# Order of work in the second attention pass, four slots in the last normalisation, and second ranks in pieces of 256 columns

## The edit

Three parts. (1) The second ranks: the mask (`tensor_scalar`) and the masked copy (`copy_predicated`) over 1024 columns are each issued as four instructions of 256 columns; the scan is not divided. (2) The last normalisation uses four slots in place of two for the normalised tile and for the PSUM banks, and `gt` runs two tiles behind the transposes in place of one. (3) In the second attention pass DVE's order within an iteration becomes sum_parts, logits of group n+1, selections of n+2, messages of n+1; before it was sum_parts, selections of n+2, and then logits and messages of n+1 together. The four transposed selections get four PSUM banks in place of two, and PE no longer waits for ACT's copies within a group.

```diff
+        turned = (0, 1, 6, 7)
...
+            pieces = [bass.ds(i * (J2 // 4), J2 // 4) for i in range(4)]
+
+            def member_of(i, h):
+                for w in pieces:
+                    v.tensor_scalar(members2[i % 3][:, w], hi[:, w], iota_r[:, col(h)], None, ALU.is_equal)
+
+            def take_rank(i):
+                for w in pieces:
+                    v.copy_predicated(rank[:, w], members2[i % 3][:, w], scans2[i % 2][:, w])
+
             with dve.Fori(0, NT // SEVEN, 1) as c:
-                v.tensor_scalar(members2[0], hi, iota_r[:, col(c * SEVEN)], None, ALU.is_equal)
+                member_of(0, c * SEVEN)
                 dve.drain()
                 for i in range(SEVEN):
                     if i:
-                        v.copy_predicated(rank, members2[(i - 1) % 3], scans2[(i - 1) % 2])
+                        take_rank(i - 1)
                     v.tensor_tensor_scan(scans2[i % 2], on, members2[i % 3], off[:, col(c * SEVEN + i)],
                                          ALU.mult, ALU.add)
...
-            ln_scalar(act, 3)
+            root_scalar(act, "ln", sm[:, 2, 0:NT], sm[:, 0, 0:NT], 4)
+            for t in range(NT):
+                act.wait_ge(S("ln_turned"), 3 * NT + t + 1)
+                a.copy(xtile(t), pb[t % 4][:, 0:D]).then_inc(S("ln_xt"), 1)
...
             for t in range(NT):
                 pe.wait_ge(S("ln_normed"), 3 * NT + t + 1)
+                if t > 3:
+                    pe.wait_ge(S("ln_xt"), 3 * NT + t - 3)
+                for h in range(2):
+                    m = te_.transpose(pb[t % 4][:, h * P:h * P + P], fin_slots[t % 4][:, h * P:h * P + P], ident[:, :])
+                m.then_inc(S("ln_turned"), 1)
                 if t > 1:
-                    pe.wait_ge(S("ln_xt"), 3 * NT + t - 1)
-                for h in range(2):
-                    m = te_.transpose(pb[t % 2][:, h * P:h * P + P], xn[:, t % 2, h * P:h * P + P], ident[:, :])
-                m.then_inc(S("ln_turned"), 1)
-                if t:
-                    gt(t - 1)
+                    gt(t - 2)
...
             def turn(n, b):
                 pe.wait_ge(S("gb_sel"), n + 1)
                 for g in range(NG):
-                    if g >= 2:
-                        pe.wait_ge(S("gb_selT"), n * NG + (g - 1))
                     for c in range(GRP):
-                        m = te_.transpose(pb[g % 2][:, :].bitcast(BF16)[:, c * P:c * P + P],
+                        m = te_.transpose(pb[turned[g]][:, :].bitcast(BF16)[:, c * P:c * P + P],
...
             with dve.Fori(1, NIT2 // 2 - 1, 1) as q:
                 for b in range(2):
                     n = q * 2 + b
                     sum_parts(n - 1, 1 - b)
+                    logits(n + 1, 1 - b, q + b)
                     select(n + 2, b, n + 3)
-                    messages(n + 1, 1 - b, q + b)
+                    messages(n + 1, 1 - b)
...
             selT(0)
             selT(1)
+            weights(0)
             with act.Fori(0, NIT2 - 2, 1) as n:
-                weights(n)
+                weights(n + 1)
                 selT(n + 2)
```

More of the change, by code:

```diff
@@ L525, in bin_second @@
                     if i + 1 < SEVEN:
-                        v.tensor_scalar(members2[(i + 1) % 3], hi, iota_r[:, col(c * SEVEN + i + 1)], None,
-                                        ALU.is_equal)
+                        member_of(i + 1, c * SEVEN + i + 1)
                     dve.drain()
-                v.copy_predicated(rank, members2[(SEVEN - 1) % 3], scans2[(SEVEN - 1) % 2])
+                take_rank(SEVEN - 1)
                 dve.drain()
@@ L1140, in selT @@
                     a.copy(a_selT[:, g * GRP:g * GRP + GRP, :].rearrange("p s n -> p (s n)"),
-                           pb[g % 2][:, :].bitcast(BF16)[:, 0:GRP * P]).then_inc(S("gb_selT"), 1)
+                           pb[turned[g]][:, :].bitcast(BF16)[:, 0:GRP * P]).then_inc(S("gb_selT"), 1)
             def weights(n):
@@ L1147, in _ @@
             selT(1)
+            weights(0)
             with act.Fori(0, NIT2 - 2, 1) as n:
-                weights(n)
+                weights(n + 1)
                 selT(n + 2)
-            weights(NIT2 - 2)
             weights(NIT2 - 1)
@@ L1398, in gt @@
                 pe.wait_ge(S("ln_xt"), 3 * NT + t + 1)
-                if t > 1:
-                    pe.wait_ge(S("gt_dve"), t - 1)
+                if t > 3:
+                    pe.wait_ge(S("gt_dve"), t - 3)
                 for h in range(2):
-                    m = te_.matmul(pb[2 + t % 2][:, 0:16], xt[:, t, h, :], a_wg[:, h, :], start=(h == 0), stop=(h == 1))
+                    m = te_.matmul(pb[4 + t % 4][:, 0:16], xt[:, t, h, :], a_wg[:, h, :], start=(h == 0), stop=(h == 1))
                 m.then_inc(S("gt_mm"), 1)
@@ L1405, in _ @@
                 pe.wait_ge(S("ln_normed"), 3 * NT + t + 1)
-                if t > 1:
-                    pe.wait_ge(S("ln_xt"), 3 * NT + t - 1)
-                for h in range(2):
-                    m = te_.transpose(pb[t % 2][:, h * P:h * P + P], xn[:, t % 2, h * P:h * P + P], ident[:, :])
-                m.then_inc(S("ln_turned"), 1)
-                if t:
-                    gt(t - 1)
+                if t > 3:
+                    pe.wait_ge(S("ln_xt"), 3 * NT + t - 3)
+                for h in range(2):
+                    m = te_.transpose(pb[t % 4][:, h * P:h * P + P], fin_slots[t % 4][:, h * P:h * P + P], ident[:, :])
+                m.then_inc(S("ln_turned"), 1)
+                if t > 1:
+                    gt(t - 2)
+            gt(NT - 2)
             gt(NT - 1)
@@ L1877, in gt_row @@
                 dve.wait_ge(S("gt_mm"), t + 1)
-                v.tensor_copy(a_rows[:, t, 0:16], pb[2 + t % 2][:, 0:16]).then_inc(S("gt_dve"), 1)
+                v.tensor_copy(a_rows[:, t, 0:16], pb[4 + t % 4][:, 0:16]).then_inc(S("gt_dve"), 1)
             dve.wait_ge(S("w_gat"), 16 * 6)
             for t in range(NT):
-                if t > 1:
-                    dve.wait_ge(S("ln_turned"), 3 * NT + t - 1)
-                v.tensor_scalar(xn[:, t % 2, :], xs[:, t, :], one(mean, t), one(rstd, t),
+                if t > 3:
+                    dve.wait_ge(S("ln_turned"), 3 * NT + t - 3)
+                v.tensor_scalar(fin_slots[t % 4], xs[:, t, :], one(mean, t), one(rstd, t),
                                 ALU.subtract, ALU.mult).then_inc(S("ln_normed"), 1)
[L1885 to L1888, removed]
+                if t > 3:
+                    gt_row(t - 4)
+            for t in range(NT - 4, NT):
+                gt_row(t)
             dve.drain()
@@ L1958, in select, with logits @@
                                 ALU.is_equal).then_inc(S("gb_sel"), 1)
-            def messages(n, b, rnd):
+            def logits(n, b, rnd):
                 dve.wait_ge(S("gb_eg"), n + 1)
@@ L1971, in messages @@
                 v.drain().then_inc(S("gb_z"), 1)
+            def messages(n, b):
+                rows = a_gr[:, b, :, :]
                 dve.wait_ge(S("gb_ee"), n + 1)
@@ L1987, in _ @@
             select(1, 1)
-            messages(0, 0, 0)
+            logits(0, 0, 0)
+            messages(0, 0)
+            logits(1, 1, 0)
             select(2, 0, 3)
-            messages(1, 1, 0)
+            messages(1, 1)
             sum_parts(0, 0)
+            logits(2, 0, 1)
             select(3, 1, 4)
-            messages(2, 0, 1)
+            messages(2, 0)
             with dve.Fori(1, NIT2 // 2 - 1, 1) as q:
@@ L1997, in _ @@
                     sum_parts(n - 1, 1 - b)
+                    logits(n + 1, 1 - b, q + b)
                     select(n + 2, b, n + 3)
-                    messages(n + 1, 1 - b, q + b)
+                    messages(n + 1, 1 - b)
             sum_parts(NIT2 - 3, 1)
-            messages(NIT2 - 1, 1, NIT2 // 2 - 1)
+            logits(NIT2 - 1, 1, NIT2 // 2 - 1)
+            messages(NIT2 - 1, 1)
             sum_parts(NIT2 - 2, 0)
```

## The computation

```python
h = (x_flat @ W_gat).reshape(M, HEADS, NUM_EXPERTS)
a_src = (h * att_src).sum(-1)
a_dst = (h * att_dst).sum(-1)
e = jax.nn.leaky_relu(a_src[src] + a_dst[dst], negative_slope=0.2)
e_max = jax.ops.segment_max(e, dst, num_segments=M)          # first attention pass
ee = jnp.exp(e - e_max[dst])                                 # second attention pass, from here
denom = jax.ops.segment_sum(ee, dst, num_segments=M)
msg = h[src] * alpha[:, :, None]
agg = jax.ops.segment_sum(msg, dst, num_segments=M)
```

## Where the time went without the edit

| | value |
|---|---|
| median of three runs | 11295.55 us (11294.36 to 11301.52) |
| the profiled execution, its own time | 11297.26 us |
| its span | 11295.6 us |
| granted TensorE clock, mean | 0.786 of full speed |
| busy: PE, DVE, ACT, POOL | 6868.3, 5861.0, 2145.9, 7903.0 us |
| busy share: PE, DVE, ACT, POOL | 61%, 52%, 19%, 70% |

### Its profile

The page is one execution under the profiler, slowest core; times in us unless marked ns, Lnnn a source line. Parts: engine busy times, 40 slices in busy tenths (PEclk is TensorE's granted clock), DMA queues, the critical chain, the costliest instruction groups (busy, mean ns, idle before and its releaser), DMA issues.

```text
span 11295.6 us, 159746 instructions
## 1 busy us (share of the span) xinstructions
PE 6868.3 (61%) x32485; PEld 5093.8 (45%) x32486; DVE 5861.0 (52%) x15795; ACT 2145.9 (19%) x6393; POOL 7903.0 (70%) x8521
## 2 busy tenths in 40 slices
PE   0840355594977555655565566556555699999342
PEld 0320233352634555655565555555555645554331
DVE  9542355525044555555555555555555555555667
ACT  0310233311225000100010001001000155555221
POOL 5777777777776777777777777777777477777332
PEclk9975677766989777877787778778777799999555
DMA  0320233300010333433343334334333322222102
GB/s 24 128 79 1 75 104 105 105 6 9 1 29 10 105 105 105 122 105 105 105 122 105 105 109 118 105 104 122 105 105 105 83 37 40 41 40 45 58 21 82
DMA packets 484944, 868.80 MB, mean 77 GB/s; under 512 B 178413, under 2 KB 316505, under 8 KB 478297
## 3 DMA queue, kind: packets, MB, share of 16 engines
q0 software_dynamic: 333248, 671.98, 22.1%
q1 hardware_dynamic: 151576, 195.51, 5.2%
HBM read 731.10 MB, written 135.82 MB: 77 GB/s over the span
## 4 chain that ended last, share of the span: by engine, by line
POOL 33%; issue 26%; PE 22%; DVE 11%; DVEq 4%; DMA 2%; ACT 1%; SPq 1%; POOLq 0%; ACTq 0%
POOL ring L638 17%; POOL ring L894 8%; POOL bins L576 7%; PE pb L1371 6%; PE pb L1161 3%; PE pb L1195 3%; DVE big L1842 2%; DVE big L1591 2%; PE pb L1291 2%; PE pb L1382 2%; PE pb L1282 2%; DVEq L1580 1%; DVE sel L1956 1%; DVE sel L656 1%; PE pb L1494 1%
## 5 line engine op out<-in xcount | busy, mean ns | idle before, releaser
L1371 PE MATMUL pb<-sel,ring 128*128 128x128 f32 x16640 | 2959.6, 352 | 2122.0 <-issue 1573.9
L1371 PEld LDWEIGHTS pb<-sel,ring 128*128 128x128 f32 x16640 | 2749.0, 258 | 2336.4 <-issue 1727.1
L638 POOL DMA_INDIRECT ring<-featA,idx x2496 | 2369.7, 949 | 803.2 <-issue 747.5
L1842 DVE TENSOR_TENSOR big<-big,pb 128x256 f32 x4160 | 1754.1, 422 | 2259.4 <-issue 1220.1
L638 POOL DMA_INDIRECT ring<-featB,idx x1664 | 1580.9, 950 | 535.0 <-issue 497.8
L894 POOL DMA_INDIRECT ring<-rows,idx x1120 | 1057.0, 944 | 448.9 <-issue 339.8
L656 DVE TENSOR_SCALAR sel<-iota_r,tab 128x128 f32<-128x128 f32 x5008 | 1142.5, 315 | 312.1 <-issue 304.3
L576 POOL DMA_INDIRECT bins<-pay x1024 | 1001.7, 978 | 372.6 <-issue 372.6
L1010 ACT COPY idx<-tab 128x4 int32 (+1 forms) x1040 | 202.2, 195 | 4840.4 <-PE pb L1371 4840.4
L576 POOL DMA_INDIRECT bins<-big x782 | 839.5, 1074 | 365.0 <-issue 288.0
L1195 PE MATMUL pb<-ring,sel 128*128 128x257 f32 x1664 | 593.1, 519 | 746.8 <-issue 448.2
(11 more groups left out here) (396 smaller groups left out, 7333.7 us busy)
## 6 DMA issues: line engine op xcount, KB each, us to landing
hr<-big SPq DMA_DIRECT2D x49, 1024.0 KB, 3.9
ring<-featA,idx POOLq DMA_INDIRECT x2496
ring<-featB,idx POOLq DMA_INDIRECT x1664
ye<-xn SPq DMA_DIRECT2D x196, 128.0 KB
big<-ye SPq DMA_DIRECT2D x196, 128.0 KB, 3.1
ring<-rows,idx POOLq DMA_INDIRECT x1120
bins<-pay POOLq DMA_INDIRECT x1024
ag<-ring SPq DMA_DIRECT2D x70, 208.0 KB, 2.0
```

What stands on the lines that cost most here:

```text
L638: nc.gpsimd.indirect_dma_start(dst_of(s), None, table, bass.IndirectOffsetOnAxis(ap=idx[:, s, :], axis=0)).then_inc(S(f"{ph}_got{g}"), 16)
L1371: m = te_.matmul(sums(s)[:, h * P:h * P + P], ring[:, s, h * P:h * P + P], sel[:, s, :], start=True, stop=True)
L1842: v.tensor_tensor(o, o, sums(s), ALU.add)
```

## Timing with the edit

Change in run time: -0.38%.

The kernel became a little faster, by far less than forecast: 11248.44 us (11245.84 to 11253.42, 6 runs) beside 11295.38 us of the kernel before in the same sessions, a ratio of 0.9962 with a 95% interval of 0.9949 to 0.9974.

What follows compares the result with a forecast made beforehand. The prediction took DVE to set the second attention pass's pace and the last scatter to gate the first graph stage. Gains of 165, 45 and 5 us add to 215 us, giving 11080 us, range 11030 to 11140 us.

Steps and rivals of the forecast that it cites:

- The second pass: Second attention pass: an iteration falls by 2.4 us to 7.4 us, which over 70 iterations gains 165 us.
- The step that failed: Second attention pass: DVE sets the pace, and nearly all of its 2.9 us idle per 9.82 us iteration should go.
- 1.88 us for the exponent: Second attention pass: DVE's idle time per iteration waiting for ACT's exponent, to be filled by the 2.29 us selection.
- 1.04 us for the weighted sums: Second attention pass: DVE's idle time per iteration waiting for PE's sums of the group before, to be filled by the logits.
- the pace forecast: Second attention pass: 7.4 us for an iteration in the new order, 2.4 us less than the 9.82 us read.
- The wait for node values: Second attention pass: logits may come too early for PE's node values, leaving some 0.2 us of wait per iteration.
- Second ranks: Ranks beside POOL's scatters: shorter DVE instructions let the last scatter finish earlier, gaining 45 us.
- an estimated loss of 75: Second ranks: POOL gets 26 scatter instructions through in 50 us instead of 38, losing about 75 us over 108 scatters.
- Last normalisation: Last normalisation: PE is busy 19.97 of 20 us at half clock, so more slots gain little, 5 us.

## Review

### Why the prediction was wrong

The forecast was 11080 us; the changed kernel takes 11248.

**Main cause: a register load on TensorE, which the old order mostly hid, lies fully on the path in the new order.** The second pass was forecast to gain 165 us and gained 16. In each iteration PE loads eight tile numbers from SBUF into its registers, and checks them, before it starts the weighted sums of a group. After the change PE sits idle for 2.83 or 3.37 us there, with the messages long ready. The load instruction is only 0.59 us of this; the rest goes by with eight register operations (146 ns each) and their range assertions (18 ns each). With that load moved behind the weighted sums, and nothing else altered, the changed kernel fell from 11248 to 11101 us and its period from 9.77 to about 7.5 us. Taking the load away altogether (the node values then always come from tile 0) gives the same picture from the other side:

| | with the load, us | without, us | the load costs |
|---|---|---|---|
| kernel before | 11294.39 | 11231.65 | 63 us |
| changed kernel | 11248.44 | 11092.37 | 156 us |

Up to 9 us of the 156, the distance to the kernel with the load moved, belong to the node values, whose addresses then need no registers.

Before, the load ran while DVE made the messages, for which PE had to wait in any case, and stuck out by about 1 us in 10.1. In the new order the messages are ready a microsecond before the node values end. DVE adds parts and makes logits beside the load, but the weighted sums wait for neither: they wait for the load alone, and the next selections for them. So the loop is: selections 2.29, transposes to node values 3.2, load 2.8 to 3.4, weighted sums 0.98, with about 0.2 us between release and start, together 9.5 to 10.0 us. That is the period measured. The selections wait because they overwrite a slot that the weighted sums read; a third slot was not tried.

**The step that failed** was to take DVE as the pace-setter and to count both its waits, 1.88 us for the exponent and 1.04 us for the weighted sums, as 2.4 us gained in each iteration. The first wait did go. The second had been put down to PE's matmuls alone, to be filled by the logits; but it held PE's load as well, and it grew to 2.4 and 2.9 us. The forecast followed PE's chain only as far as the node values and never asked what PE does between them and the weighted sums. The trace of the kernel before did show it: an idle stretch of 2.8 to 3.3 us before the weighted sums (L1514) in every iteration, marked "issue", a wait that no semaphore explains, in about half of them. The node values (L1502) and DVE's last message instruction (L281) end before it:

```profile
10702.61 1.32 PE L1502 MATMUL pb<-tab,big 128*128 x16
...
10705.50 0.49 DVE L281 TENSOR_TENSOR tab<-tab 128x320 bf16<-128x320 f32 x1
...
10706.77 0.98 PE L1514 MATMUL pb<-tab,sel 128*128 128x60 bf16 x16 [2.83 <-DVEq L1979]
...
10717.08 0.98 PE L1514 MATMUL pb<-tab,sel 128*128 128x60 bf16 x16 [3.33 <-issue]
```

**What was right in it:** without the load the new order runs at the pace forecast, 7.4 us (7.32 and 7.51 in turn). The wait for node values that it allowed, 0.2 us in an iteration, is 10.9 us over 70 groups in the changed kernel, 0.16 each. But the saving counted was not the one that the order brings. With the load left out of both kernels, the period is 9.12 us in the old order and 7.4 in the new, and the whole pass 647.9 and 537.3 us: the new order with its extra banks is by itself worth 111 us, not 165. Of the 1.04 us that the logits were to fill, only 0.35 us in one iteration and nothing in the next was left without the load; the other 1.88 us, for the exponent, stayed. That the forecast met 7.4 us, counting 2.4 down from 9.82, is in part luck: the 9.82 held some 0.7 us of the load (the sums began 0.77 us after the messages, 0.08 without it), which the new order alone can't take away.

**A smaller loss in the pass:** once, early in the pass, DVE waited 15.2 us for a transfer of gathered rows (5.1 us before the change); the queue that carries it had just been busy for 20.5 us with loads of expert outputs. No run shows that these loads made the wait. From the first selections to the fifth the pass took 47.4 us, before 41.1. The 65 periods behind them brought 19 us, and the end of the pass 3, which leaves the 16 us gained.

**Second ranks: right in kind, too large in size.** The forecast was 45 us, called half of an estimated loss of 75 (half is 37.5); the first list's scatters were done 24 us earlier. While the ranks are made, POOL now does 30 scatters in 50 us, up from 26, but 39 when alone; the ranks take 31 us longer, as forecast. Counted over the stage, a scatter begun inside a masked copy took 1.74 us in the median while the copy was one instruction of 1.29 us, and 1.12 us with the copy in four pieces. Most of the rest is the scan, which stayed one instruction of 2.34 us: with the scan in four pieces too, POOL did 36 scatters in 50 us and the kernel took 11218.46 us, another 30 us less. The page "SBUF — State Buffer" of the Trainium skill (section "SBUF: two separate sides") says that an instruction of DVE in a mode that uses two ports, or with two SBUF inputs where GpSimd reads SBUF, takes a port pair shared with GpSimd for the whole instruction if it starts first, and that the other engine then blocks. The trace agrees for the scan: a scatter begun inside a long scan took 1.89 us where it takes 0.96 us alone, and ended 0.76 us after the scan. No run shows the port itself.

**Last normalisation: nothing gained, 5 us forecast.** Its stretch, from its first sums to the first gather that follows, is 84.2 us before and 84.5 after. PE is busy for all 20 of 20 us in it at the 0.50 granted clock, 1.17 us for a tile, so more slots have nothing to overlap.

### What to carry to other kernels

When an engine's wait is to be filled, follow the engine it waits for through everything in its program order, the loads of registers too: in the timeline they show only as idle time marked "issue", and the view of their source line lists them. Place such a load where its engine has to wait anyway; here one line moved was worth 147 us, three times the whole change. And where DVE works beside DMAs that GpSimd issues, cut each long DVE instruction that holds them up, not only the easiest ones, as long as DVE has time to spare.

### What the runs showed that was not expected

- A load of eight numbers from SBUF into TensorE's registers, with its range checks and loop overhead, kept PE from issuing for 2.8 to 3.4 us, longer than sixteen 128x128 transposes at the 0.50 granted clock (1.89 us). The load instruction takes 0.59 us, so the checks and the register operations are the larger part; no run leaves out the assertions alone. Every second iteration takes about 0.5 us more, and the trace has the loop's branch there: 34 branches of 0.21 us for 68 iterations, with two register instructions beside each.
- The releaser that the trace names can be stale: "DVEq" stood beside PE's weighted sums in the kernel before although DVE's instruction had ended 0.77 us earlier. Without the load the same gap was 0.08 us.
- In the kernel before, 66 of the 560 POOL adds of the pass began beside DVE's selections and took 2.1 us on average, where others took 0.22. In the new order no add falls beside the selections (mean 220 ns, before 456), but POOL was not on the path and nothing was gained by it.
